# Attention residual through TensorE and ScalarE; softmax of the gate logits straight from PSUM

## What was changed

The output projection wo and its bias bo are scaled once, in place, by the gate tanh(g_xattn) on ScalarE, and TensorE adds x to the bank by a product with the identity. The bank then holds the finished residual, and a copy on ScalarE takes it to x1; VectorE's residual goes away, and its shift of the scores comes ahead of the wait for x1. For batches 0 and 1 TensorE adds the gate bias into the logits' bank through the same pick matrix (bo_rows is 32 columns wider), VectorE takes one negated maximum from PSUM, and ScalarE makes four exponentials, one for each tile, with the maximum as bias; for batch 0 they also give the sums, so that VectorE's sum for batch 0 goes away. Batches 2 and 3 keep the old way. Some waits are renumbered; the transposes of the first routing weights wait for the exponentials of batch 1 instead of its biased logits.

```diff
@@ -109,7 +109,7 @@
         masked = sb("masked", [P, 1], F32)
         side_hi, side_lo = sb("side_hi", [P, TPB * HK], F16), sb("side_lo", [P, TPB * HK], F16)
         ident16 = sb("ident16", [P, P], F16)
-        bo_rows, bo_pick = sb("bo_rows", [2 * KEYS, DIM], F16), sb("bo_pick", [2 * KEYS, P], F16)
+        bo_rows, bo_pick = sb("bo_rows", [2 * KEYS, DIM + EXPERTS], F16), sb("bo_pick", [2 * KEYS, P], F16)
         bound = sb("bound", [P, TILES * KEYS], F32)
 
         stats = sb("stats", [P, 5 * TPB * 6], F32)
@@ -180,6 +180,7 @@
         vbd_step, open_ready, bound_ready, presets = sem("vbd_step"), sem("open_ready"), sem("bound_ready"), sem("presets")
         masked_ready, ident16_ready, side_hi_ready, side_lo_ready = (
             sem("masked_ready"), sem("ident16_ready"), sem("side_hi_ready"), sem("side_lo_ready"))
+        wo_gated, bo_gated = sem("wo_gated"), sem("bo_gated")
         pick_cleared, bo_pick_ready, bo_hi_ready, bo_ready = (
             sem("pick_cleared"), sem("bo_pick_ready"), sem("bo_hi_ready"), sem("bo_ready"))
         w_hi_ready, w_split = sem("w_hi_ready"), sem("w_split")
@@ -311,6 +312,10 @@
 
             return isinstance(n, int) and n >= LAST_NORM - 1
 
+
+        def soon(n):
+
+            return not late_norm(n)
 
         HALVED = [0, 2 * BATCHES - 2, 2 * BATCHES - 1]
 
@@ -507,7 +512,7 @@
                 if not first_norm(n) or n >= 3:
                     pe.wait_ge(qf_ready, n if first_norm(n) else BATCHES)
                 if isinstance(n, int) and n == LAST_NORM:
-                    pe.wait_ge(logit_step, (n - BATCHES - 1) * 2 + 1)
+                    pe.wait_ge(logit_step, 1)
                 for t in range(TPB):
                     tr = nc.tensor.transpose(cols(norm_bank(n), t), cols(xn, t), ident)
                 tr.then_inc(xt_psum, 1)
@@ -526,7 +531,9 @@
                 for t in range(TPB):
                     out = cols(product_bank(n), t, EXPERTS)
                     th, tl = cols(xt_hi, b * TPB + t), cols(xt_lo, b * TPB + t)
-                    nc.tensor.matmul(out, th, gw_hi[:, :], start=True, stop=False)
+                    if soon(n):
+                        nc.tensor.matmul(out, bo_pick[:, :], bo_rows[:, DIM:DIM + EXPERTS], start=True, stop=False)
+                    nc.tensor.matmul(out, th, gw_hi[:, :], start=not soon(n), stop=False)
                     nc.tensor.matmul(out, th, gw_lo[:, :], start=False, stop=False)
                     mm = nc.tensor.matmul(out, tl, gw_hi[:, :], start=False, stop=True)
                 mm.then_inc(logit_psum, 1)
@@ -598,11 +605,14 @@
                 else:
                     pe.wait_ge(bo_pick_ready, 2)
                     pe.wait_ge(bo_ready, 1)
-                nc.tensor.matmul(bank[6][:, 0:DIM], bo_pick[:, :], bo_rows[:, :], start=True, stop=False)
+                nc.tensor.matmul(bank[6][:, 0:DIM], bo_pick[:, :], bo_rows[:, 0:DIM], start=True, stop=False)
+                nc.tensor.matmul(bank[6][:, 0:DIM], ident, cols(x, t.n), start=False, stop=False)
 
             def out_product(t):
                 if not t.exists:
                     return
+                if not t.after(1):
+                    pe.wait_ge(wo_gated, 1)
                 pe.wait_ge(o_t_ready, t.n + 1)
                 nc.tensor.matmul(bank[6][:, 0:DIM], o_t[:, t.par, :], a("wo"), start=False, stop=True)\
                     .then_inc(attn_psum, 1)
@@ -661,7 +671,7 @@
                 prob_transposes(Tile(c, r, -1))
                 out_product(Tile(c, r, -3))
                 if (c, r) == CW_AT:
-                    pe.wait_ge(logit_step, (CW_NORM - BATCHES) * 2 + 1)
+                    pe.wait_ge(exp_ready, CW_NORM - BATCHES + 1)
                     for pair in range(PAIRS_B):
                         cw_transpose(0, pair)
                 scores(Tile(c, r, 1))
@@ -837,7 +847,12 @@
             sides_hi(1)
             act.wait_ge(rows_loaded, 16)
             nc.scalar.activation(gates[:, :], rows[:, ROW_G:ROW_G + 2], ACT.Tanh).then_inc(gates_ready, 1)
-            nc.scalar.activation(bo_rows[:, :], rows[0:2 * KEYS, ROW_BO:ROW_BO + DIM], ACT.Copy).then_inc(bo_hi_ready, 1)
+            act.wait_ge(gates_ready, 1)
+            bo_own = rows[0:2 * KEYS, ROW_BO:ROW_BO + DIM]
+            nc.scalar.activation(bo_own, bo_own, ACT.Copy, scale=gates[0:2 * KEYS, 0:1]).then_inc(bo_gated, 1)
+            nc.scalar.activation(a("wo"), a("wo"), ACT.Copy, scale=gates[:, 0:1]).then_inc(wo_gated, 1)
+            act.wait_ge(bo_gated, 1)
+            nc.scalar.activation(bo_rows[:, :], rows[0:2 * KEYS, ROW_BO:ROW_BO + DIM + EXPERTS], ACT.Copy).then_inc(bo_hi_ready, 1)
             copy_hi(1)
 
             def prob_t_copy(t):
@@ -878,7 +893,13 @@
             def expert_exps(n):
                 b = n - BATCHES
                 act.wait_ge(logit_ready, b + 1)
-                nc.scalar.activation(cols(expd, b, TE), logit_of(n), ACT.Exp).then_inc(exp_ready, 1)
+                if late_norm(n):
+                    nc.scalar.activation(cols(expd, b, TE), logit_of(n), ACT.Exp).then_inc(exp_ready, 1)
+                    return
+                for t in range(TPB):
+                    ins = nc.scalar.activation(cols(expd, b * TPB + t, EXPERTS), cols(product_bank(n), t, EXPERTS), ACT.Exp,
+                                               bias=cols(lmax, t, 1), accum_out=cols(lsum, t, 1) if b == 0 else None)
+                ins.then_inc(exp_ready, 1)
 
             def cw_t_copy(b, pair):
                 act.wait_ge(cwt_psum, b * PAIRS_B + (pair + 1))
@@ -899,11 +920,18 @@
                 act.wait_ge(b2_loaded, 16 * B2_LOADS)
                 nc.scalar.activation(b2_hi[:, :], b2[:, :], ACT.Copy).then_inc(b2_hi_ready, 1)
 
+            def residual_copy(t):
+                if not t.exists:
+                    return
+                act.wait_ge(attn_psum, t.n + 1)
+                nc.scalar.activation(cols(x1, t.n), bank[6][:, 0:DIM], ACT.Copy).then_inc(x1_ready, 1)
+
             def step(c, r):
                 if (c, r) == B2_AT:
                     b2_high()
                 runs_out = isinstance(c, int) and c >= LOOP_END
                 prob_t_copy(Tile(c, r, -1))
+                residual_copy(Tile(c, r, -3))
                 if (c, r) == CW_AT:
                     first_cw_t_copy()
                 if runs_out and r == 2:
@@ -1154,14 +1182,6 @@
                 nc.vector.tensor_tensor(heads(o_n[:, t.par, :]), weighted(t)[:, :, 0:HD], per_head(rden[:, t.par, :], HD),
                                         ALU.mult).then_inc(o_ready, 1)
 
-            def residual(t):
-
-                if not t.exists:
-                    return
-                dve.wait_ge(attn_psum, t.n + 1)
-                nc.vector.scalar_tensor_tensor(cols(x1, t.n), bank[6][:, 0:DIM], gates[:, 0:1], cols(x, t.n),
-                                               ALU.mult, ALU.add).then_inc(x1_ready, 1)
-
             def residual_wait(t):
                 if t.exists:
                     dve.wait_ge(x1_ready, t.n + 1)
@@ -1208,12 +1228,20 @@
                                         rows[:, ROW_GB:ROW_GB + EXPERTS].unsqueeze(1).to_broadcast([P, TPB, EXPERTS]),
                                         ALU.add).then_inc(logit_step, 1)
 
+            def logits_negated_maximum(n):
+                b = n - BATCHES
+                dve.wait_ge(logit_psum, b + 1)
+                if b >= 1:
+                    dve.wait_ge(exp_ready, b)
+                nc.vector.tensor_reduce(lmax[:, :], product_bank(n)[:, 0:TE].rearrange("p (t e) -> p t e", t=TPB), AXX,
+                                        ALU.max, negate=True).then_inc(logit_ready, 1)
+
             def logits_maximum(n):
-                dve.wait_ge(logit_step, (n - BATCHES) * 2 + 1)
+                dve.wait_ge(logit_step, (n - LAST_NORM + 1) * 2 + 1)
                 nc.vector.tensor_reduce(lmax[:, :], by_expert(n), AXX, ALU.max).then_inc(logit_step, 1)
 
             def logits_shifted(n):
-                dve.wait_ge(logit_step, (n - BATCHES) * 2 + 2)
+                dve.wait_ge(logit_step, (n - LAST_NORM + 1) * 2 + 2)
                 nc.vector.tensor_tensor(by_expert(n), by_expert(n), per_head(lmax[:, :], EXPERTS), ALU.subtract)\
                     .then_inc(logit_ready, 1)
 
@@ -1221,8 +1249,9 @@
             def route_sums(b, t0, nt, item):
                 ex = span(expd, (b * TPB + t0) * EXPERTS, nt * EXPERTS).rearrange("p (t e) -> p t e", t=nt)
                 dve.wait_ge(exp_ready, b + 1)
-                nc.vector.tensor_reduce(lsum[:, 0:nt], ex, AXX, ALU.add).then_inc(lsum_ready, 1)
-                dve.wait_ge(lsum_ready, item + 1)
+                if item >= 1:
+                    nc.vector.tensor_reduce(lsum[:, 0:nt], ex, AXX, ALU.add).then_inc(lsum_ready, 1)
+                    dve.wait_ge(lsum_ready, item)
                 nc.vector.reciprocal(lrec[:, 0:nt], lsum[:, 0:nt]).then_inc(lrec_ready, 1)
 
             def cw_low(b, pair, pairs=1):
@@ -1279,10 +1308,10 @@
```

(10 more changed lines are left out.)

## The program it belongs to

```python
# attention, B=4, S=512, D=128, H=16, 32 keys
out = softmax(mask(q k^T / sqrt(8)) + attn_bias) v            # q, k, v with biases
x = x + tanh(g_xattn[0]) * (out @ Wo.T + bo)                  # the residual

# experts, on xf = layernorm(x)
scores = softmax(xf @ gw + gb)                                # 32 experts
keep   = 4 best of 8 groups (group score: sum of its two best)
cw     = scores of the 4 best experts within keep, 0 elsewhere
y = sum_e cw[:, e] * ((silu(xf @ w1e + b1e) * (xf @ w3e + b3e)) @ w2e + b2e) + shared(xf)
x = x + tanh(g_ffn[0]) * y
```

## Where the time went without the edit

| | |
|---|---|
| time, median of 3 runs | 235.77 us (234.34 to 236.3) |
| profiled execution, its own time | 236.32 us |
| profiled execution, span | 234.5 us |
| mean granted clock of TensorE | 0.985 |
| TensorE busy over the span | 211.9 us (90%) |
| VectorE | 187.0 us (80%) |
| GpSimd | 157.7 us (67%) |
| ScalarE | 150.7 us (64%) |

### Its profile

The page is one execution under the profiler, slowest core; times in us unless marked ns, Lnnn a source line. Parts: engine busy times, 40 slices in busy tenths (PEclk is TensorE's granted clock), DMA queues, the critical chain, the costliest instruction groups (busy, mean ns, idle before and its releaser), DMA issues.

```text
span 234.5 us, 4169 instructions
## 1 busy us (share of the span) xinstructions
PE 211.9 (90%) x1120; PEld 113.0 (48%) x1120; DVE 187.0 (80%) x487; ACT 150.7 (64%) x283; POOL 157.7 (67%) x211
## 2 busy tenths in 40 slices
PE   6758879999599789799999899999999999999983
PEld 2524556667377564344544354444454444444431
DVE  4567979997999987799985889976889876768771
ACT  3347466787365768567779676676666766676661
POOL 1678995998578336889654877666685666555561
PEclk9999979999979999999999999999999999999999
DMA  5895000000000067557045585254585354477301
GB/s 174 292 421 240 1 3 0 3 3 0 0 4 0 13 177 160 112 103 167 1 136 121 114 182 137 45 131 124 119 179 151 86 155 111 99 176 163 107 0 45
DMA packets 12360, 24.92 MB, mean 106 GB/s; under 512 B 1234, under 2 KB 2228, under 8 KB 12340
## 3 DMA queue, kind: packets, MB, share of 16 engines
q1 hardware_dynamic: 12340, 24.69, 40.6%
HBM read 23.38 MB, written 1.31 MB: 105 GB/s over the span
## 4 chain that ended last, share of the span: by engine, by line
PE 46%; POOL 11%; issue 5%; DVE 3%; ACT 2%; POOLq 0%; DVEq 0%; ACTq 0%
PE bank L481 15%; PE bank L482 14%; PE bank L483 14%; POOL side_lo L1599 7%; POOL w_lo L1490 2%; PE bank L589 1%; PE bank L718 1%; ACT L946 1%; ACT prob_t L849 1%; DVE smax L1187 0%; POOL rstd L1455 0%; PE bank L617 0%; ACT xn L794 0%; DVE score L1196 0%; DVE bank L1181 0%
## 5 line engine op out<-in xcount | busy, mean ns | idle before, releaser
L1599 POOL TENSOR_TENSOR side_lo<-prob_t,side_hi 128x512 f16<-128x512 f32 x67 | 77.6, 1159 | 42.1 <-ACT side_hi L965 41.1
L1334 DVE SCALAR_TENSOR_TENSOR bank<-bank,fb,score 128x512 f32<-128x512 f32 x63 | 47.6, 755 | 13.8 <-PE bank L483 12.9
L965 ACT ACTIVATE side_hi<-prob_t 128x512 f16<-128x512 f32 x67 | 42.0, 627 | 25.0 <-DVE prob_t L1343 24.7
L957 ACT ACTIVATE score<-bank,fb 128x512 f32<-128x512 f32 x68 | 46.3, 681 | 14.8 <-PE bank L483 13.7
L481 PE MATMUL bank<-xt_hi,w_hi 128*128 128x512 f16 x136 | 51.5, 379 | 0.0
L482 PE MATMUL bank<-xt_lo,w_hi 128*128 128x512 f16 x136 | 51.5, 379 | 0.0
L483 PE MATMUL bank<-xt_hi,w_lo 128*128 128x512 f16 x136 | 51.5, 379 | 0.0
L1343 DVE TENSOR_TENSOR prob_t<-bank,cw_all 128x512 f32<-128x512 f32 x63 | 43.6, 692 | 6.5
L481 PE MATMUL bank<-side_hi,w_hi 128*128 128x512 f16 (+1 forms) x69 | 26.0, 377 | 4.1 <-POOL side_lo L1599 3.9
L483 PE MATMUL bank<-side_hi,w_lo 128*128 128x512 f16 (+1 forms) x69 | 25.9, 376 | 0.0
L482 PE MATMUL bank<-side_lo,w_hi 128*128 128x512 f16 (+1 forms) x69 | 25.9, 376 | 0.0
(11 more groups left out here) (156 smaller groups left out, 347.3 us busy)
## 6 DMA issues: line engine op xcount, KB each, us to landing
cw_all<-cw_scratch SPq DMA_DIRECT2D x24, 512.0 KB, 6.2
cw_all<-cw_scratch SPq DMA_DIRECT2D x8, 384.0 KB, 5.4
w_raw<-w_in SPq DMA_DIRECT2D x3, 960.0 KB, 10.0
x<-x_in SPq DMA_DIRECT2D x4, 256.0 KB, 8.0
cw_all<-cw_scratch SPq DMA_DIRECT2D x8, 128.0 KB, 3.0
fside<-fside_in SPq DMA_DIRECT2D x1, 768.0 KB, 9.0
y_out<-x SPq DMA_DIRECT2D x3, 256.0 KB, 6.9
att<-att_in SPq DMA_DIRECT2D x1, 512.0 KB, 5.0
```

What stands on the lines that cost most here:

```text
L957: nc.scalar.activation(silu[:, par, :], bank[2 * par][:, :], ACT.Silu, bias=cols(fb, FB_B1 + j, 1)).then_inc(silu_ready, 1)
L965: nc.scalar.activation(h_hi[:, (b + r) % HBUFS, :], h_v[:, (b + r) % 2, :], ACT.Copy).then_inc(h_hi_ready, 1)
L1334: nc.vector.scalar_tensor_tensor(h_u[:, :], h_u[:, :], cols(fb, FB_B3 + j, 1), silu[:, par, :], ALU.add, ALU.mult).then_inc(u_ready, 1)
L1599: nc.gpsimd.tensor_tensor(h_lo[:, at, :], h_v[:, (b + r) % 2, :], h_hi[:, at, :], ALU.subtract)\
```

## Expected

VectorE was taken to bound the attention stage until about 80 us. Saved 6.0 us, less 1.5 for TensorE or GpSimd, less 0.9 for ScalarE's order: 3.6 off 235.8, 232.2 us, range 229.6 to 235.4.

## Measured

Faster: a run takes 0.64% less time than it did.

| | before | after |
|---|---|---|
| time, median of 17 runs | 235.83 us (234.34 to 238.29) | 234.22 us (233.38 to 237.1) |
| ratio to before | | 0.9936, 95% interval 0.9909 to 0.9962 |
| span of the profiled execution | 234.5 us | 233.7 us |
| VectorE busy over the span | 187.0 us | 180.3 us |
| TensorE busy over the span | 211.9 us | 216.4 us |

What follows compares the result with a forecast made beforehand.

Steps and rivals of the forecast that it cites:

- VectorE bounds the attention stage: Until about 80 us VectorE is the limit, busy 9.83 and 9.69 us of two 10 us stretches; TensorE's 9.2 to 9.3 overlaps.
- The one wait of TensorE that was quoted, 0.81 us: In the attention stage TensorE stood 0.81 us waiting for ScalarE's exponential of the scores, which follows VectorE's shift.
- About 6 us come back to VectorE: On its saturated stretch VectorE regains about 6 us, from the residual and the gates of two batches.
- 1.0 us of idle time ahead of the residual: From 24 to 80 us, VectorE's 1.0 us idle before the residuals was counted as saved with them.
- Less 1.5 us where TensorE or GpSimd becomes the limit: 1.5 us taken off the 6.0 us saved, for tiles in which TensorE or GpSimd becomes the limit.
- The identity product fits into TensorE's waits in plain tiles: The added product, about 0.2 to 0.39 us a tile, fits TensorE's waits except in tiles also carrying a query or transposes.
- The last three tiles are worth nothing: After 80 us the last three tiles run at TensorE's and ScalarE's latency, so VectorE's saving is worth nothing there.
- ScalarE's chained operations at the start cost at most 1 us: At the kernel's start, three chained operations on ScalarE cost at most about 1 us.
- The 0.9 us set aside for ScalarE's order: 0.9 us taken off the saving because the exponential of the scores stands behind ScalarE's new copy and short exponentials.

## Afterwards

### Why the prediction was wrong: TensorE, not VectorE, sets the pace of most tiles

**Main cause.** The change saved 1.6 us instead of 3.6, since in most tiles of the attention VectorE's time is not what counts in the changed kernel, while TensorE got work that does count: a product of x with the identity in each tile, and in two batches four products that add the gate bias. With 341 ns of VectorE work a tile put back in the residual's old place (5.5 us in all) the kernel took 234.32 us against 234.22; by ratios to the kernel before that is 0.5 us more, and at most 1.5. With the gate bias products left out of TensorE's queue it took 232.28 us, and with one bias product a batch instead of four, all else the same, 232.84 us. So about 1.4 us of the missing 2.0 were lost in the way the gate bias was put on TensorE. The traces agree: between the same out products (one a tile, at full clock), four bias products a batch took 0.61 us more than one from tile 1 to 7 (24.18 against 23.57 us) and 0.65 more from tile 8 to 15 (26.22 against 25.57, the first with VectorE's work put back). The whole price of the gate bias on TensorE, 1.9 us, is about what is missing from the forecast.

**"VectorE bounds the attention stage": the step that failed.** It was read from VectorE's busy share, 9.83 and 9.69 us of 10, and TensorE's 9.2 to 9.3 was set aside as modelled. The one wait of TensorE that was quoted, 0.81 us, stands on the row of a weight load; the products themselves waited 0.68 us. TensorE's waits over a longer stretch were the better witness. Over 38 to 64 us it waited 3.1 us before, 1.7 of them in a single place, and 0.3 us after. VectorE's limit was local: the out product of tile 7 started at 59.08 us before and 59.24 after, that of tile 8 at 65.56 and 63.00. In this step, where the gate logits' three operations stood in VectorE's queue beside a key product of 1.75 us, freeing VectorE paid. From tile 1 to 7 it did not: the kernel before took 22.68 us there, and the change without the identity product 23.52. That kernel has 0.34 us less VectorE work in each tile, and on TensorE only the bias products more, which cost 0.88 us in the whole change there (24.18 us with them and 23.30 without). If they cost the same here, hardly anything of VectorE's freed time came through. TensorE's queue and the loop from TensorE over VectorE and ScalarE back to it were about as long as VectorE's work. ScalarE's copy of x, which replaced the residual, is part of that loop, and whether it lengthened it was not tested by itself.

**"About 6 us come back to VectorE": right in size, wrong in worth.** VectorE's busy time fell by 6.7 us (187.0 to 180.3). The residual was the larger part of it. With the residual moved and the gates left as before, the ratio to the kernel before was 0.9995 (0.9946 to 1.0044), so nothing that can be measured came of it. With only the gates changed it was 0.9953 (0.9905 to 1.0001). The shares of the two are not sharper than these intervals. The forecast also counted 1.0 us of idle time ahead of the residual as saved; that was a wait for TensorE, and it came back as waits for ScalarE's copy, 5.5 us in all.

**"Less 1.5 us where TensorE or GpSimd becomes the limit": too small, with a term left out.** This deduction was to cover all that TensorE's new work costs. GpSimd's part in it was not tested; from 38 to 64 us neither TensorE nor VectorE has a wait for GpSimd in either trace. The prediction had no cost at all for the gate bias products. A batch's logits took 0.30 us on TensorE before (74.67 to 74.97 us, 12 products 0.03 us apart) and 1.08 us from the first bias product on after, since each change between the 64-row bias operand and the 128-row tiles cost 0.11 to 0.12 us. That is 0.78 us a batch, and 1.6 us for two. Without these products the kernel took 1.9 us less, 232.28 us, which is near the forecast 232.2; but that kernel leaves out work, and its time does not bear out that VectorE's 0.34 us a tile was worth its full size. The Trainium skill, TensorEngine Tiling (Array Packing), Key Properties, says that a change of tiling mode drains the TensorEngine; the trace's steps of 0.11 and 0.12 us around each 64-row product agree with a cost at each change, but no run here varied the rows to show that it is this one.

**"The identity product fits into TensorE's waits in plain tiles": half right.** The product that adds x took 0.32 us a tile, start to start (53.95 to 54.27 us), within the 0.2 to 0.39 forecast. With it left out, the kernel came only 0.5 us lower by ratios (0.9916 against 0.9936, less than the intervals can tell apart), and TensorE then waited 2.1 us from 38 to 64 us for ScalarE instead of 0.3. Removing work from the engine that was the limit hit the next loop at once.

**"The last three tiles are worth nothing": the sign of the cost was missed.** VectorE's saving was indeed worth nothing there, but the identity product was not free. The out products of tiles 12 to 15 lay 9.43 us apart before, 10.53 after and 9.72 without that product.

**"ScalarE's chained operations at the start cost at most 1 us": they cost nothing seen.** These scale wo and bo by the gate. The first exponential of the scores started at 20.82 us after and 20.96 before. The 0.9 us set aside for ScalarE's order was not tested by itself. VectorE's statistics waited 5.5 us for ScalarE's copy of x, most of it after 78 us; that VectorE had time to spare is shown by the 5.5 us of work put back, which cost 0.1 to 0.5 us, but only for the place where that work stood.

**The clock.** From tile 13 to tile 15 the shifts of the scores lay 8.09 us apart in the trace after (72.24 to 80.33 us), with a half-clock stretch in between, and 6.63 us in the trace with the VectorE work put back (72.87 to 79.50), at full clock: 1.5 us for one stretch of 3.5 us, in which TensorE had no wait. The sum had no term for this. It also limits what the two profiles can say of the 1.6 us: the changed kernel's lead of 1.3 us at tile 1 (35.06 against 36.40 us) has another source than VectorE, as far as the traces tell: the kernel before had a half-clock stretch from 30 to 34 us and the changed one had none, and the changed kernel with one bias product a batch, which had such a stretch there too, reached tile 1 at 36.69. How much of the 1.6 us comes from where the stretches fell stays open.

### What to carry to other kernels

When several engines read over 90% busy, as VectorE (98%), GpSimd (96%) and TensorE (93%) did here from 40 to 50 us, the share does not name the limit; ask how long each engine waited and for whom, tile by tile, and follow one instruction a tile through both traces. Adding the removed work back at the same place tells cheaply whether an engine's time counts. When work moves to TensorE, count the starts around each new product as well as its columns: here a bias of four column groups cost 0.6 us a batch less as one product ahead of the others than as four between them.

### What was not expected of the hardware

A product of 32 columns with a 64-row stationary operand between products with 128-row ones cost 0.11 us going in and 0.12 us coming out, where products of equal kind start 0.03 us apart. An exponential that also sums (128x32) was followed by a record of 0.20 to 0.22 us that reads the sum, so that four of them held ScalarE from 58.60 to 59.64 us; the second batch's four, without sums, took 0.81 us, and the one exponential of 128x128 before had taken 0.31 us.
